# Layer 1 of a graph kernel: edge sums by sorted gathers, or by edge matrices of block pairs

## What was changed

The sort, the records in DRAM and stage 3's gathers are taken out. An edge now belongs to a pair of blocks (the `dst` block, and a bucket that is its `src` block; the loop edges have two buckets of their own, so there are 51). Stage 2 visits in step i the 36 tiles that hold the edges into block i, ranks them within their buckets by matmuls with bfloat16 one-hots, and sums each edge's packed lanes and its weight into a table [rank, bucket] that stays in SBUF. In stage 3, for each of the 49 `src` blocks and each of the 51 buckets, VectorE makes two one-hots of 128 x 128 from the table, TensorE multiplies them to an edge matrix of 128 x 128, ScalarE copies it from PSUM, and TensorE multiplies it with both halves of the bucket's normalized rows, which stay in SBUF. A flag picks a general path when a bucket holds over 128 edges; this case's inputs don't take it. Stage 1 keeps the table of layer 0 and gains a few passes over the edge list ahead of its first block.

```diff
+BUCKETS = BLOCKS + 2
+BUCKET_STRIDE = 64
+SPLIT, SPLITS = 9, 4
+VISIT = SPLIT * SPLITS
+CHUNK = CH // P
+NCH = 2 * -(-BUCKETS // (2 * CHUNK))
...
+        ps_sum = [ps_seg[0], ps_seg[1], ps_seg[0]]
+        ps_rank, ps_tab = ps_seg[2], ps_y2[1]
+        ps_edge, ps_side = ps_seg[0:2], ps_y2[1]
...
-            def scatter(i, q):
-
-                wait(pool, c_rec, 4 * (i + 1))
-                hold(pool)
-                for t in range(PASS_TILES):
-                    pool.indirect_dma_start(records, bass.IndirectOffsetOnAxis(ap=place_i[:, q, t:t + 1], axis=0),
-                                            rec_out[:, q, t, :], None).then_inc(c_out[q], 16)
...
-            def record_group(i):
-                for s in range(BSLOTS):
-                    wait(pool, b_in[s], 16 * (i + 1))
-
-                    if not isinstance(i, int):
-                        pool.wait_ge(b_mm, BSLOTS * (i - 1) + s + 1)
+            general1 = general_flag1(pool)
+            pool.wait_ge(m_out[0], M_OUT * ((BATCHES + 1) // 2))
+            pool.wait_ge(m_out[1], M_OUT * (BATCHES // 2))
+            pool.wait_ge(s_tab, 16)
+            with pool.If(general1):
+                pool.dma_start(lane_src.bitcast(I32), src_lanes).then_inc(g1["in"], 16)
+                pool.dma_start(lane_dst.bitcast(I32), dst_lanes).then_inc(g1["in"], 16)
+                pool.dma_start(lane_w, norm1_lanes).then_inc(g1["in"], 16)
+                with pool.Fori(0, GROUPS) as g:
+                    pool.wait_ge(g1["idx"], g + 1)
                     hold(pool)
-                    for t in range(BG):
-                        pool.indirect_dma_start(bring[s][:, t, :], None, table1,
-                                                bass.IndirectOffsetOnAxis(ap=rec_in[:, s, t, 0:1], axis=0)
-                                                ).then_inc(b_rows[s], 16)
...
+            def rank_begin(i):
+
+                if isinstance(i, int) and i == 0:
+                    dve.wait_ge(f_tiles, 2)
+                    dve.wait_ge(s_cfw, 16)
+                dve.load(first_reg, first_tile[0:1, bass.ds(i, 1)])
+                first = dve.snap(first_reg, min_val=0, max_val=LANE_TILES - VISIT)
+                wait(dve, t_v, SPLITS * i)
+                dve.tensor_scalar(in_block, cfw[:, 0, bass.ds(first, VISIT)], block_base[:, bass.ds(i, 1)], None,
+                                  ALU.subtract).then_inc(t_cl, 1)
+                dve.wait_ge(t_cl, i + 1)
+
+                wait(dve, t_rank, SPLITS * i)
+                dve.tensor_tensor(in_bucket[:, :, :], iota_b[:, :].unsqueeze(1).broadcast_to([P, VISIT, BUCKETS]),
+                                  in_block.unsqueeze(2).broadcast_to([P, VISIT, BUCKETS]),
+                                  ALU.is_equal).then_inc(t_oh, 1)
+                dve.wait_ge(t_oh, i + 1)
+                return first
+
+            def rank_split(i, k, first):
+                m = SPLITS * i + k
+                tiles = slice(SPLIT * k, SPLIT * (k + 1))
+                totals = ps_rank[:, SPLIT * BUCKETS:(SPLIT + 1) * BUCKETS]
+                dve.wait_ge(t_rank, m + 1)
+                if k + 1 < SPLITS:
+
+                    dve.tensor_scalar(carried, totals, 1.0 / P, None, ALU.mult).then_inc(t_carry, 1)
+                else:
+
+                    dve.wait_ge(t_cnt, 2 * i + 2)
+                    dve.tensor_tensor(count_most[:, :], count_most[:, :], totals, ALU.max).then_inc(t_cnt, 1)
+                    dve.tensor_tensor(count_sum[:, :], count_sum[:, :], totals, ALU.add).then_inc(t_cnt, 1)
+                wait(dve, t_pos, m)
+                dve.tensor_tensor(ranked[:, :, :], ps_rank[:, 0:SPLIT * BUCKETS]
+                                  .rearrange("p (t b) -> p t b", b=BUCKETS), in_bucket[:, tiles, :],
+                                  ALU.mult).then_inc(t_take, 1)
+                dve.wait_ge(t_take, m + 1)
+                wait(dve, t_v, m)
+                dve.tensor_reduce(rank[:, tiles], ranked[:, :, :], AX_X, ALU.add).then_inc(t_pos, 1)
+
+                wait(dve, t_sum, m - 1)
+                for n in range(2):
+                    dve.tensor_tensor(fields[k % 2][:, :, n, :], in_bucket[:, tiles, :],
+                                      cfw[:, 1 + n, bass.ds(first + SPLIT * k, SPLIT)].unsqueeze(2)
+                                      .broadcast_to([P, SPLIT, BUCKETS]), ALU.mult).then_inc(t_in, 1)
+                dve.wait_ge(t_pos, m + 1)
+                dve.wait_ge(t_in, 2 * m + 2)
+                dve.tensor_tensor(at_rank[k % 2][:, :, :], iota_w[:, :].unsqueeze(1).broadcast_to([P, SPLIT, P]),
+                                  rank[:, tiles].unsqueeze(2).broadcast_to([P, SPLIT, P]),
+                                  ALU.is_equal).then_inc(t_v, 1)
+
+            def rank_end(i):
+
+                dve.wait_ge(t_sum, SPLITS * (i + 1))
+                dve.tensor_copy(tab_made4[:, :, :, bass.ds(i, 1)],
+                                ps_tab[:, 0:2 * BUCKETS].rearrange("p (a b o) -> p a b o", a=2, o=1)).then_inc(t_tab, 1)
...
+            def step0(i):
+                more = not (isinstance(i, int) and i == STEPS - 1)
+                nodes = not (isinstance(i, int) and i == 0)
+                first = rank_begin(i)
+                for s in range(SLOTS):
+                    add_window(i, s)
+                    if nodes and s == SLOTS - 1:
+                        dve.wait_ge(l0["acc"][s], i + 1)
+                        sums_out(i - 1)
+                    if more:
+                        prepare(i + 1, s)
+                    rank_split(i, s, first)
+                if nodes:
+                    node_sum(i - 1)
+                rank_split(i, SLOTS, first)
+                if nodes:
+                    node_norm(i - 1)
+                    node_route(i - 1)
+                rank_end(i)
+                if nodes:
+                    node_ffn(i - 1)
...
+            def decode(i):
+
+                at_block = bass.ds(i, 1)
+                spread, own = slice(0, BLOCKS), slice(BLOCKS, BUCKETS)
+                wait(dve, e_oh, NCH * i)
+                for n, to in enumerate((picked[:, 0, :], pair_w[:, :])):
+                    dve.tensor_copy(to[:, spread], tab4[:, n, at_block, :].rearrange("p o i -> p (o i)")
+                                    ).then_inc(e_dec, 1)
+                    dve.tensor_copy(to[:, own], tab4[:, n, own, at_block].rearrange("p b o -> p (b o)")
+                                    ).then_inc(e_dec, 1)
+                dve.wait_ge(e_dec, DEC_STEPS * i + 4)
+                dve.tensor_scalar(picked[:, 1, :], picked[:, 0, :], P.bit_length() - 1, None,
+                                  ALU.logical_shift_right).then_inc(e_dec, 1)
+                dve.tensor_scalar(picked[:, 2, :], picked[:, 0, :], P - 1, None, ALU.bitwise_and).then_inc(e_dec, 1)
+                dve.wait_ge(e_dec, DEC_STEPS * i + 6)
+                dve.tensor_copy(pair[:, :, :], picked[:, 1:3, :]).then_inc(e_dec, 1)
+                dve.wait_ge(e_dec, DEC_STEPS * i + 7)
+
+            def side_onehots(i, c):
+
+                b0, n = CHUNKS[c]
+                m = NCH * i + c
+                wait(dve, e_built, m - 1)
+                dve.tensor_tensor(side_dst[c % 2][:, 0:n, :], iota_w[:, :].unsqueeze(1).broadcast_to([P, n, P]),
+                                  pair[:, 0, b0:b0 + n].unsqueeze(2).broadcast_to([P, n, P]), ALU.is_equal)
+                for j in range(n):
+                    ins = dve.tensor_scalar(side_src[c % 2][:, j, :], iota_w[:, :], pair[:, 1, b0 + j:b0 + j + 1],
+                                            pair_w[:, b0 + j:b0 + j + 1], ALU.is_equal, ALU.mult)
+                ins.then_inc(e_oh, 1)
+
+            def side_ahead(i, c):
+
+                more = not (isinstance(i, int) and i == BLOCKS - 1)
+                if c + 2 < NCH:
+                    side_onehots(i, c + 2)
+                elif more:
+                    if c + 2 == NCH:
+                        decode(i + 1)
+                    side_onehots(i + 1, c + 2 - NCH)
+
+            def take_side(i):
+
+                dve.wait_ge(e_sum, NCH * (i + 1))
+                wait(dve, d1["mul"], i)
+                dve.scalar_tensor_tensor(out=sideT.rearrange("p (k c) -> p k c", k=KD),
+                                         in0=acc[:, :, bass.ds(i * P, P)], scalar=general[:, 2:3],
+                                         in1=ps_side[:, 0:KD * P].rearrange("p (k c) -> p k c", k=KD),
+                                         op0=ALU.mult, op1=ALU.add).then_inc(e_side, 1)
+                dve.wait_ge(e_side, i + 1)
...
+            def evict_edges(i, c):
+
+                b0, n = CHUNKS[c]
+                m = NCH * i + c
+                act.wait_ge(e_built, m + 1)
+                wait(act, e_sum, m - 1)
+                hold(act)
+                act.activation(edge_sum[c % 2][:, 0:n * P], ps_edge[c % 2][:, 0:n * P], ACT.Copy).then_inc(e_out, 1)
...
+            def sum_slot(i, s):
```

(171 more changed lines are left out.)

688 lines of the change are left out of this document (267 added, 421 removed).

## The program it belongs to

```python
def _L0_gnn_ref(h, weight, norm, src, dst, rel_type):
    transformed = jnp.einsum('ni,rio->rno', h, weight)          # 16 relations
    msg = transformed[rel_type, src] * norm
    return jax.ops.segment_sum(msg, dst, num_segments=h.shape[0])
# L0_ffn: the upper half of the nodes by a router score goes through 256 -> 1024 -> 256 (gelu)
def _L1_gnn_ref(ego, edge_row, edge_col, edge_val, W1, b1, W2, b2):
    side = segment_sum(edge_val[:, None] * ego[edge_col], edge_row)
    sum_emb = leaky_relu((ego + side) @ W1.T + b1)
    return leaky_relu(ego * side @ W2.T + b2) + sum_emb
# L1_ffn: 8 experts 256 -> 512 -> 256 (relu), every expert computed for every node, top 2 combined
x = x + _L0_gnn_ref(_layernorm(x), L0_gnn_weight, edge_weight1, src, dst, edge_type_16)
x = x + _L0_ffn_ref(_layernorm(x)[None], ...)[0]
x = x + _L1_gnn_ref(_layernorm(x), src, dst, edge_weight, ...)   # rows are src, so not sorted
x = x + _L1_ffn_ref(_layernorm(x)[None], ...)[0]
```

## The kernel as it stood

| what | value |
| --- | --- |
| measured, median of 3 | 6687.62 us (6685.42 to 6690.77) |
| span of the profiled execution | 6695.6 us |
| PE busy | 5080.8 us, 76% |
| DVE busy | 3394.5 us, 51% |
| POOL busy | 4808.5 us, 72% |
| scatters of stage 1, L588, x1452 | 1449.0 us busy, 546.3 us idle just before them |
| gathers of stage 2, L610, x1617 | 1538.7 us busy, 493.0 us idle just before them, 490.5 of them issue |
| gathers of stage 3, L655, x1536 | 1470.6 us busy |

### Profiler output for the unedited kernel

One profiled execution on the slowest core, in us unless ns is written; L12 is line 12 of the kernel. 1 busy time (PEld: TensorE's weight loads), 2 busy tenths in 40 slices (PEclk: granted clock), 3 DMA queues, 4 the chain that ended last, 5 costly groups with the idle time before them and its releaser, 6 DMA issues.

```text
span 6695.6 us, 105708 instructions
## 1 busy us (share of the span) xinstructions
PE 5080.8 (76%) x31670; PEld 4266.4 (64%) x31670; DVE 3394.5 (51%) x10988; ACT 1046.1 (16%) x2751; POOL 4808.5 (72%) x4981
## 2 busy tenths in 40 slices
PE   5565565665626777777777774399999999999999
PEld 3222232222316777677777773389999999999998
DVE  8566565665642333333333334556666666666663
ACT  0000000000000111111111111012222222222223
POOL 2777777777777777777777777777777777777760
PEclk9788787888865777777777776589999999999999
DMA  2111111111123333333333332433333333333361
GB/s 111 59 55 67 55 55 55 68 55 67 55 91 103 112 112 112 113 112 112 113 112 112 112 112 55 143 113 114 114 114 109 108 109 108 109 108 109 108 96 16
DMA packets 397405, 629.55 MB, mean 94 GB/s; under 512 B 218474, under 2 KB 280946, under 8 KB 390676
## 3 DMA queue, kind: packets, MB, share of 16 engines
q0 software_dynamic: 212304, 441.24, 24.0%
q10 hardware_dynamic: 21168, 115.61, 4.3%
q1 hardware_dynamic: 163860, 71.89, 4.1%
HBM read 494.70 MB, written 133.65 MB: 94 GB/s over the span
## 4 chain that ended last, share of the span: by engine, by line
POOL 48%; PE 34%; issue 16%; DVE 1%; DMA 1%; POOLq 0%; DVEq 0%; ACT 0%; ACTq 0%; SPq 0%
POOL ring L610 22%; POOL records L588 21%; PE ps_seg L1616 11%; PE ps_y L1603 10%; PE ps_h L1594 10%; POOL records L644 2%; POOL ring L655 1%; PE ps_seg L1571 1%; PE ps_t L1635 0%; DVE onehot L710 0%; PE ps_t L1420 0%; DMA out_x<-w_sb 0%; PE ps_t L1580 0%; PE ps_seg L1511 0%; DMA records<-rec_out,place_i 0%
## 5 line engine op out<-in xcount | busy, mean ns | idle before, releaser
L610 POOL DMA_INDIRECT ring<-table,idx x1617 | 1538.7, 952 | 493.0 <-issue 490.5
L655 POOL DMA_INDIRECT ring<-table,rec_in x1536 | 1470.6, 957 | 539.2 <-issue 467.6
L588 POOL DMA_INDIRECT records<-rec_out,place_i x1452 | 1449.0, 998 | 546.3 <-issue 440.3
L1511 PE MATMUL ps_seg<-onehot,ring 128*128 128x64 f32 x6468 | 965.2, 325 | 267.2 <-DMA ring<-table,idx 267.2
L1511 PEld LDWEIGHTS ps_seg<-onehot,ring 128*128 128x128 f32 x6468 | 957.5, 240 | 277.9 <-DMA ring<-table,idx 275.4
L1616 PE MATMUL ps_seg<-onehot,ring 128*128 128x64 f32 x6144 | 772.2, 281 | 140.6 <-DMA ring<-table,rec_in 139.2
L1616 PEld LDWEIGHTS ps_seg<-onehot,ring 128*128 128x128 f32 x6144 | 757.5, 200 | 148.5 <-DMA ring<-table,rec_in 145.0
L1257 DVE TENSOR_TENSOR acc<-acc,ps_seg 128x128 f32 x1728 | 497.9, 288 | 637.7 <-PE ps_seg L1616 351.3
L1594 PEld LDWEIGHTS ps_h<-hT,arena 128*128 128x128 f32 x6272 | 760.1, 192 | 19.4 <-issue 1.7
L1594 PE MATMUL ps_h<-hT,arena 128*128 128x128 f32 x6272 | 768.1, 276 | 0.7 <-issue 0.7
L1603 PE MATMUL ps_y<-arena,hid 128*128 128x256 f32 x3136 | 765.3, 387 | 4.3 <-DVE w_sb L1230 4.3
(11 more groups left out here) (229 smaller groups left out, 5644.7 us busy)
## 6 DMA issues: line engine op xcount, KB each, us to landing
table<-arena ACTq DMA_DIRECT2D x49, 2048.0 KB, 6.6
ring<-table,idx POOLq DMA_INDIRECT x1617, 2.7
ring<-table,rec_in POOLq DMA_INDIRECT x1536
records<-rec_out,place_i POOLq DMA_INDIRECT x1452
arena<-in_ew SPq DMA_DIRECT2D x2, 4096.0 KB, 20.5
rec_in<-records SPq DMA_DIRECT2D x441, 6.0 KB, 1.8
xa<-in_x SPq DMA_DIRECT2D x49, 128.0 KB
xb<-in_x SPq DMA_DIRECT2D x49, 128.0 KB, 2.1
```

The costliest lines, as they stand in the source:

```text
L588: pool.indirect_dma_start(records, bass.IndirectOffsetOnAxis(ap=place_i[:, q, t:t + 1], axis=0), rec_out[:, q, t, :], None).then_inc(c_out ...
L610: pool.indirect_dma_start(ring[:, s, t, :], None, table0, bass.IndirectOffsetOnAxis(ap=idx[:, s, t:t + 1], axis=0)).then_inc(l0["rows"][s] ...
L655: pool.indirect_dma_start(bring[s][:, t, :], None, table1, bass.IndirectOffsetOnAxis(ap=rec_in[:, s, t, 0:1], axis=0)).then_inc(b_rows[s], 16)
L1511: ins = pe.matmul(ps_seg[s][:, k * WIN:(k + 1) * WIN], ring[:, s, t, k * P:(k + 1) * P], onehot[:, s, t, :], start=(t == 0), stop=(t == TG ...
```

## A guess before measuring

Stage 1 was taken as bound by scatters, then TensorE, stage 2 by gathers, stage 3 by TensorE. The sum 6688 - 1230 + 280 + 900 gave about 6640 us, range 6400 to 6920, with chance 0.54 for faster.

## Timing with the edit

Run time went up by 2.6%.

The kernel after the change takes 6865.22 us (median of 4 runs, 6861.38 to 6865.98), the kernel before 6686.91 us in the same runs. The ratio is 1.0263, with a 95% interval of 1.0248 to 1.0277: the change makes the kernel slower by 2.6%.

A forecast was written before the change was run, and what follows sets the result against it.

The forecast's parts named there:

- The range: Whole kernel: between 6400 and 6920 us, around an expected 6640 us.
- VectorE and ScalarE stay below it.: Stage 3: TensorE stays the bound with 18 us more a step; VectorE and ScalarE need less time than it.
- 18 us a step: Stage 3: 144 window-sum records go, 306 records of 128 columns come; over 49 steps plus 900 us.
- some 17 us for a block: Stage 1 without scatters: TensorE's 32 records of about 0.45 us, transposes and a short wait set the pace.
- 1230 us: Stage 1: the gain from falling from 2150 to about 920 us once the scatters are gone.
- 280 us for the ranks and the table: Stage 2: a step grows from 41.2 to 47 us as TensorE and VectorE wait for each other.
- The named way to the other side: Stage 2: mutual waits hold TensorE near three quarters clock, 54 us a step, kernel about 6950 us; chance of slower 0.39.
- The selection pass between the stages: Between stages 2 and 3: the selection keeps its 165 us.

## Afterwards

### Why the prediction was wrong

**The outcome.** 6640 us was forecast, slightly faster than before, and 6865 us came, slower by 2.6%. The range held the time; the side was missed. The main cause of the measured outcome is that layer 1's edges in matrix form need 306 float32 records of 128 columns a step on TensorE, which was already full, in place of 144 records of 64 columns, and that five more microseconds a step are lost around ScalarE's copies. Stage 3 grew by 1058 us and stage 2 by 212 us, while stage 1 gained 1106 us. Without any edge work a step of stage 3 takes 32.3 us; with it, 71.0 us. Of the 38.7 us between, 33.5 us are records, and 5.2 us came back when the copies were put ahead of ScalarE's other work, which made the kernel 6621.9 us, 1.0% faster than the kernel before. The order on one engine that is busy 28% of the time thus decides between slower and slightly faster.

**The step that failed: "VectorE and ScalarE stay below it."** The prediction took stage 3 as bound by TensorE at 100% busy and full clock, with 18 us more a step. The busy shares of the two other engines are indeed lower, but the order of work on ScalarE was not looked at. Each chunk of edge matrices goes from TensorE over ScalarE back to TensorE, and ScalarE works through its instructions in the order of the program. Twice a step a copy stood behind an instruction that waited for VectorE and then loaded a table. Ahead of the square root ScalarE was idle 3.8 us for VectorE's mean and variance and loaded for 1.28 us, and TensorE waited 2.3 us; ahead of the exp it was 1.6 us and 1.28 us, and TensorE waited 1.0 us. After most of the longer waits TensorE's records also ran at about half clock for 3 to 4 us: in the step looked at, 16 of them in 3.60 us at a granted clock of 0.53, in place of 1.95 us. With the order changed and all work kept, TensorE was busy 100% and a step took 65.8 us, 18.1 us above the 47.7 us of before: the records of a step were summed rightly and the wait was left out. The Trainium skill says, in TensorE: Matmul & The Clock Gate, under Architectural detail in the paragraph on engine queue depths, that VectorE and ScalarE are strictly first in, first out. The trace agrees, as no copy passes the square root though it was ready up to 2.4 us before the square root could begin. The Trainium skill's page ScalarE: Activation LUTs, under What ACT_TABLE_LOAD costs, gives 1283 ns for the load, which is the 1.28 us of the trace, and about 1380 ns more for a drain; here the square root begins within 0.02 us of the load's end, so the trace does not show that second part.

**Stage 3 had a second error, the other way.** 18 us a step was booked as 900 us. With the copies put first, a step did take 18.1 us more than before, but the stage from its first edge product to the end grew by 815 us. 49 steps of 18.1 us would be 887 us; its first and last steps, where the rest must lie, were not looked at. The missing wait (243 us) less these 85 us is the 158 us by which stage 3 was forecast too low.

**Stage 1: the end was right, the gain too large.** It was forecast to end near 920 us, with some 17 us for a block; the first gather of stage 2 came at 911 us. But the gain was counted from 2150 us, where the earlier kernel's first gather is at 2017 us, so that 1230 us were booked in place of 1106 us. That the scatters bound this stage is borne out, as their work and the issue time between them make 1889 of the 2017 us. But their going is not all of the gain: with the scatters alone taken out of the kernel before, the first gather came at 1480 us, 537 us earlier, and the other 569 us came only where the ranking work of that stage was gone too.

**Stage 2: right in kind, a little too dear.** The prediction took 280 us for the ranks and the table; the gathers' stretch grew by 212 us, and fell back to its old 2030 us when both were left out. It was put down to TensorE and VectorE waiting for each other, with other work in the same order. That is about half of it: once in nearly every step the gathers wait 1.5 to 3.8 us for indices that VectorE computes after a wait for TensorE, 110 us in all and 15 us without the ranks. The other half was not in the prediction: the gathers themselves become slower beside VectorE's long comparisons (1023 ns in place of 952 ns in the mean, 115 us in all).

**The named way to the other side was not the one.** It was a stage 2 at three quarters of the clock with steps of 54 us. The clock there was 0.93 and the step about 46 us. The selection pass between the stages kept its length within 5 us, as forecast.

**How the terms add up.** Stage 3 was forecast 158 us too low and stage 1 124 us too low; stage 2 was forecast 68 us too high. With the 5 us between the stages that makes 219 of the 227 us between the forecast sum (6638 us) and the outcome; the other 8 us are the difference between the profiled span of before (6695.6 us) and its median (6687.6 us), from which the sum started. With the copies first the kernel would have come out within 20 us of the forecast, but by luck: the 124 us of stage 1 would then have been nearly cancelled by the 68 us of stage 2 and the 85 us of stage 3.

### What to carry to other kernels

When an engine with a small busy share is put into a loop that goes from TensorE through it and back, list what stands ahead of it in its program order, and what that in turn waits for: here a square root and an exp, each waiting for VectorE (3.8 and 1.6 us) and then loading a table (1.28 us), cost TensorE 5.2 us a step in waits and half clock, and moving the copies ahead of them brought all of it back. Count TensorE's work in records before trading a gather for matmuls: the gathers of stage 3 were hidden behind a full TensorE, and the matrices that replaced them were not. Before booking what a change removes, find the event at which the next stage begins in the trace, and not where a slice of the page changes its look.

### What the runs showed of the hardware

- A float32 matmul record of 64 columns and one of 128 columns cost about the same at full clock: 16 records of 64 columns started 1.73 us before the next group in the kernel before (0.108 us each), and 16 of 128 columns took 1.79 us in the changed kernel's chain (0.112 us each).
- Gathers issued by GpSimd became slower beside two long comparisons of VectorE: 0.95 us in the median, 2.30 us for one that began during a comparison of 2.07 us over 1836 bfloat16 elements, and 952 ns in the mean again once that work was left out. Of the 321 gathers over 1.0 us, 319 overlap one of the two. Which property of the instruction does this was not tried: 11 comparisons of 64 elements in a row (2.77 us) left a gather beside them at 0.95 us.
- In the one run whose stage 3 gathers all read the same row, the DMA engines were busy 93% at 82 GB/s, where gathers by varied indices moved 110 GB/s at 38%.
- After 33 of 43 waits of 2.3 us TensorE's records ran at about half clock for 3.2 to 4.2 us (one such stretch has a granted clock of 0.53), beginning up to 1.4 us after the wait's end; after 10 of them, and after all 42 waits of 1.0 us, they did not. The two stages with no such waits (stage 3 before, 4500 to 6500 us, and stage 3 with the copies first, 4000 to 6000 us) had a granted clock of 1.00.
